# Sort of a graph kernel: the rows of a turn are staged one turn later, behind the placing of the next turn

## The edit

`place_turn` is cut in two. The first part (rank, flags, slots) keeps the name; the second, from the wait for the scatters of two turns before, is `stage_rows`. The calls are put one turn apart: placing of turn n + 1, then staging of turn n. `slot_at`, `spilled`, `spilled_bf` and the two small results in PSUM get two places each. The number and the sizes of the operations in a turn stay.

```diff
--- before.py
+++ after.py
@@ -286,9 +286,10 @@
         earlier = carve(2, QUAD * EDGE_LANES // 2).bitcast(BF16)[0:EDGE_LANES]
         ranks_of = carve(TURN, BLOCKS)[0:EDGE_LANES]
         stage_row = carve(2, TURN)[0:EDGE_LANES].bitcast(I32)
-        pair_rank, slot_at, spilled, list_at, shift = (carve(TURN)[0:EDGE_LANES] for _ in range(5))
+        pair_rank, list_at, shift = (carve(TURN)[0:EDGE_LANES] for _ in range(3))
+        slot_at, spilled = (carve(2, TURN)[0:EDGE_LANES] for _ in range(2))
         list_upto, list_new = carve(TURN), carve(TURN)
-        spilled_bf = carve(TURN // 2).bitcast(BF16)[0:EDGE_LANES]
+        spilled_bf = carve(2, TURN // 2).bitcast(BF16)[0:EDGE_LANES]
 
 
         list_rec = carve(2, LIST_COLS, REC)
@@ -405,8 +406,8 @@
         block_numbers = psum[:, 5 * BANK:5 * BANK + BLOCKS]
         lane_number = psum[0:BLOCKS, 5 * BANK + BLOCKS:5 * BANK + BLOCKS + 1]
         pair_counts = psum[0:BLOCKS, 4 * BANK:4 * BANK + QUAD_COLS]
-        list_ranks = psum[:, 7 * BANK:7 * BANK + TURN]
-        list_counts = psum[:, 7 * BANK + TURN:7 * BANK + 2 * TURN]
+        list_ranks = [psum[:, k * BANK:k * BANK + TURN] for k in (6, 7)]
+        list_counts = [psum[:, k * BANK + TURN:k * BANK + 2 * TURN] for k in (6, 7)]
         list_totals = psum[:, 0:QUAD_COLS]
         list_within, list_added = banks(1, 2), banks(3, 2)
         src_psum, dist_psum = psum[:, 0:SRC_CHUNKS * LANES], psum[:, 4 * BANK:4 * BANK + SRC_CHUNKS * LANES]
@@ -948,7 +949,7 @@
             step(v.engine_nop())
             mark_turn(0, 0, 16)
 
-            def place_turn(chain, j, s, first):
+            def place_turn(chain, j, s):
                 turn = 2 * j + s
                 at = bass.ds(turn * TURN, TURN)
                 for q in range(2):
@@ -967,33 +968,45 @@
                         src_marks[:, s, q * QUAD:(q + 1) * QUAD, :], ALU.mult))
                 chain.after(looked)
                 chain(v.tensor_reduce(pair_rank, ranks_of, AX, ALU.add))
-                v.tensor_scalar(spilled_bf, pair_rank, float(CAP), None, ALU.is_ge).then_inc(spilled_ready, 1)
-                v.tensor_scalar(spilled, pair_rank, float(CAP), None, ALU.is_ge)
+                v.tensor_scalar(spilled_bf[:, s, :], pair_rank, float(CAP), None, ALU.is_ge).then_inc(spilled_ready, 1)
+                v.tensor_scalar(spilled[:, s, :], pair_rank, float(CAP), None, ALU.is_ge)
                 chain(v.tensor_scalar(pair_rank, pair_rank, float(CAP), None, ALU.min))
-                chain(v.scalar_tensor_tensor(slot_at, pair_rank, float(SLOT_TILES), base_row[:, at], ALU.mult, ALU.add))
-
+                chain(v.scalar_tensor_tensor(slot_at[:, s, :], pair_rank, float(SLOT_TILES), base_row[:, at], ALU.mult,
+                                             ALU.add))
+
+            def stage_rows(chain, j, s, first):
+                turn = 2 * j + s
+                at = bass.ds(turn * TURN, TURN)
                 if not first:
                     dve.wait_ge(scatter_claimed[s], j)
                     dve.wait_ge(scattered[s], 16 * TURN * j)
                 v.tensor_copy(stage[:, s, :, 0].bitcast(I32), src_row[:, at])
                 dve.wait_ge(spilled_counted, turn + 1)
-                chain(v.tensor_copy(list_new, list_counts))
+                chain(v.tensor_copy(list_new, list_counts[s]))
                 chain(v.tensor_tensor_scan(list_upto, list_new, list_new, run_list[:, 0:1], ALU.add, ALU.max))
                 v.tensor_copy(run_list[:, :], list_upto[:, TURN - 1:TURN])
                 chain(v.tensor_tensor(list_at, list_upto[0:EDGE_LANES, :], list_new[0:EDGE_LANES, :], ALU.subtract))
-                chain(v.tensor_tensor(list_at, list_at, list_ranks[0:EDGE_LANES, :], ALU.add))
-                chain(v.scalar_tensor_tensor(shift, list_at, float(LIST_ROW), slot_at, ALU.add, ALU.subtract))
-                chain(v.tensor_tensor(shift, shift, spilled, ALU.mult))
-                v.tensor_tensor(stage_row[:, s, :], slot_at, shift, ALU.add).then_inc(rows_staged, 1)
+                chain(v.tensor_tensor(list_at, list_at, list_ranks[s][0:EDGE_LANES, :], ALU.add))
+                chain(v.scalar_tensor_tensor(shift, list_at, float(LIST_ROW), slot_at[:, s, :], ALU.add, ALU.subtract))
+                chain(v.tensor_tensor(shift, shift, spilled[:, s, :], ALU.mult))
+                v.tensor_tensor(stage_row[:, s, :], slot_at[:, s, :], shift, ALU.add).then_inc(rows_staged, 1)
 
             PLACE_STEPS = 2 * 11
-            for s in range(2):
-                place_turn(step, 0, s, True)
-            with dve.Fori(0, TURNS // 2 - 1, 1) as m:
+            place_turn(step, 0, 0)
+            place_turn(step, 0, 1)
+            stage_rows(step, 0, 0, True)
+            place_turn(step, 1, 0)
+            stage_rows(step, 0, 1, True)
+            place_turn(step, 1, 1)
+            stage_rows(step, 1, 0, False)
+            with dve.Fori(0, TURNS // 2 - 2, 1) as m:
                 token = step.enter(m, PLACE_STEPS)
-                for s in range(2):
-                    place_turn(step, m + 1, s, False)
-            step.leave(token, TURNS // 2 - 1)
+                place_turn(step, m + 2, 0)
+                stage_rows(step, m + 1, 1, False)
+                place_turn(step, m + 2, 1)
+                stage_rows(step, m + 2, 0, False)
+            step.leave(token, TURNS // 2 - 2)
+            stage_rows(step, TURNS // 2 - 1, 1, False)
 
 
             step(v.tensor_scalar(count_i[:, :], run_list[0:1, 0:1], float(LIST_TURN - 1), None, ALU.add))
@@ -1875,8 +1888,8 @@
                     pe.wait_ge(dst_turned_ready, turn + 2)
                     same_blocks(1 - s)
                     pe.wait_ge(spilled_ready, turn + 1)
-                    mm(list_ranks, before_bf[0:EDGE_LANES, :], spilled_bf, start=True, stop=True)
-                    mm(list_counts, ones_bf[0:EDGE_LANES, :], spilled_bf, start=True, stop=True
+                    mm(list_ranks[s], before_bf[0:EDGE_LANES, :], spilled_bf[:, s, :], start=True, stop=True)
+                    mm(list_counts[s], ones_bf[0:EDGE_LANES, :], spilled_bf[:, s, :], start=True, stop=True
                        ).then_inc(spilled_counted, 1)
 
             pe.wait_ge(list_numbered, 1)
```

## What the kernel has to compute

```python
def _max_cut_grad(x, src, dst, edge_weight, num_nodes):
    msg = x[src] * edge_weight[:, None]
    return jax.ops.segment_sum(msg, dst, num_segments=num_nodes)
...
# 12500 nodes x 32 features, 200000 edges
h = jnp.maximum(_layernorm(x, axis=-1), 0.0)
x = x + _L0_gnn_ref(h, edge_index, edge_weight, ...)   # 8 + 4 layers, each one _max_cut_grad and one dense
h = jnp.maximum(_layernorm(x, axis=-1), 0.0)
x = x + _L1_gnn_ref(h, edge_weight, edge_attr_3, edge_index, ...)   # a convolution over the same edges
```

## Baseline

| | |
|---|---|
| time, median of 3 runs (lowest to highest) | 12216.39 us (12202.88 to 12220.63) |
| profiled execution, its time and span | 12179.6 us, 12177.9 us |
| VectorE busy over the span | 9369.5 us (77%) |
| GpSimd busy over the span | 5125.9 us (42%) |
| TensorE matmul busy over the span | 7756.9 us (64%) |
| ScalarE busy over the span | 3134.8 us (26%) |
| the sort's turns, first and last start of line 980 | 169.9 us, 2634.1 us |
| granted TensorE clock in the sort | 1.00 |

### Its profile

The page is one execution under the profiler, slowest core; times in us unless marked ns, Lnnn a source line. Parts: engine busy times, 40 slices in busy tenths (PEclk is TensorE's granted clock), DMA queues, the critical chain, the costliest instruction groups (busy, mean ns, idle before and its releaser), DMA issues.

```text
span 12177.9 us, 344970 instructions
## 1 busy us (share of the span) xinstructions
PE 7756.9 (64%) x130026; PEld 5117.4 (42%) x130039; DVE 9369.5 (77%) x19419; ACT 3134.8 (26%) x7975; POOL 5125.9 (42%) x5783
## 2 busy tenths in 40 slices
PE   2444444430067887787787788778577777777773
PEld 1333333320056666666666666666322222222221
DVE  7666666654777777777777776777899999999995
ACT  0000000003722222222222212222344444444431
POOL 2666666650021121121122112112487777777771
PEclk9999999997588898898898899889655555555655
DMA  4000001014764564464464455456121222222221
GB/s 159 21 21 21 21 21 21 21 25 176 282 189 148 156 185 144 145 195 141 146 198 138 146 178 166 152 154 195 44 36 34 37 34 37 34 36 35 37 33 17
DMA packets 717801, 1210.30 MB, mean 99 GB/s; under 512 B 176136, under 2 KB 338731, under 8 KB 713491
## 3 DMA queue, kind: packets, MB, share of 16 engines
q1 hardware_dynamic: 433940, 1057.96, 27.2%
q0 software_dynamic: 146832, 68.64, 5.3%
q10 hardware_dynamic: 136012, 67.95, 2.3%
HBM read 1051.25 MB, written 140.48 MB: 98 GB/s over the span
## 4 chain that ended last, share of the span: by engine, by line
PE 32%; DVE 20%; issue 19%; DMA 3%; POOL 2%; DVEq 1%; ACT 0%; another core or an unknown queue 0%; SPq 0%; POOLq 0%; ACTq 0%
PE psum L1926 12%; PE psum L1958 9%; PE psum L1941 6%; DVE space L1438 3%; DVE space L1472 2%; DMA space<-src_rows 2%; DVE space L1434 2%; PE psum L2033 2%; DVE space L1406 2%; PE psum L2003 2%; DVE space L1483 1%; DVE space L1416 1%; DVE space L1476 1%; PE psum L2018 1%; POOL space L786 1%
## 5 line engine op out<-in xcount | busy, mean ns | idle before, releaser
L786 POOL DMA_INDIRECT space<-feature_table,space x2000 | 2420.5, 1210 | 615.6 <-issue 615.3
L713 POOL TENSOR_TENSOR claim_out<-claim_in 128x1 f32<-128x1 f32 x1199 | 240.0, 200 | 5471.8 <-DMA table<-space 2520.5
L1926 PE MATMUL psum<-space 128*32 128x125 fp8e4 x72000 | 1649.6, 223 | 506.8 <-issue 464.7
L1137 DVE TENSOR_TENSOR space<-psum,space 128x320 f32<-128x320 f32 x2400 | 1067.2, 486 | 1050.2 <-PE psum L1941 1041.0
L2049 PE MATMUL psum<-w_mix,space 64*128 64x448 f32 x4144 | 1842.3, 986 | 0.0
L1621 ACT ACTIVATE space<-psum 128x375 f32<-128x375 f32 x2400 | 925.9, 435 | 3199.4 <-PE psum L1926 3168.9
L722 POOL DMA_INDIRECT slots<-space x1568 | 1506.9, 961 | 450.0 <-issue 424.9
L1926 PEld LDWEIGHTS psum<-space 128*32 128x32 bf16 x72000 | 1176.5, 97 | 969.3 <-issue 964.0
L1958 PE MATMUL psum<-space 128*128 128x96 bf16 x24000 | 1254.2, 205 | 66.0 <-issue 38.4
L1958 PEld LDWEIGHTS psum<-space 128*128 128x128 fp8e4 x24000 | 1083.5, 96 | 205.2 <-issue 77.6
L1866 PE MATMUL psum<-space 128*128 128x100 bf16 x1568 | 295.2, 278 | 1267.4 <-DVE space L956 1059.9
(11 more groups left out here) (278 smaller groups left out, 12180.9 us busy)
## 6 DMA issues: line engine op xcount, KB each, us to landing
space<-marks SPq DMA_DIRECT2D x2400, 320.0 KB
space<-src_rows SPq DMA_DIRECT2D x102, 640.0 KB, 4.8
marks<-space SPq DMA_DIRECT2D x100, 640.0 KB, 3.2
space<-distances ACTq DMA_DIRECT2D x200, 320.0 KB
space<-block_ids SPq DMA_DIRECT2D x198, 200.0 KB
slots<-space SPq DMA_DIRECT2D x82, 448.0 KB, 8.6
space<-feature_table,space POOLq DMA_INDIRECT x2072
slots<-space POOLq DMA_INDIRECT x1608, 2.1
```

The source lines that it names most:

```text
L786: g.indirect_dma_start(out=gathered_rows[0:SLOTS, half, t, :], out_offset=None, in_=feature_table, in_offset=bass.IndirectOffsetOnAxis(ap= ...
L1137: v.tensor_tensor(row[:, half, :], slots_of_unit[:, half, :], slot_w[:, bass.ds(at * UNIT_TILES + k * HALF_TILES, HALF_TILES)].rearrange(" ...
L1926: last = mm(pair_picked[D * g:D * (g + 1), bank, (s - s0) * PICK_COLS:(s - s0 + 1) * PICK_COLS], parts[:, q * SRC_PER_TILE + s, c, :], cel ...
```

## A guess before measuring

The sort's turn was taken as a chain of engines handing to each other, with GpSimd as floor. A cycle of 6.2 plus 5.5 us for 12.66 saves 0.9 us over 195 turns: 12,040 us, 8 in 10 between 11,760 and 12,230.

## On the chip

Change in run time: +3.3%.

The changed kernel took 12603.45 us (12578.97 to 12621.75, 8 runs), the kernel before 12199.85 us beside it: a ratio of 1.0332, with a 95% interval of 1.0317 to 1.0347. The profiled executions span 12555.9 and 12177.9 us, 378 us apart. The last rows of the sort are handed over at 3010.7 us instead of 2635.5 us, 375 us later, so 375 of the 378 us arose in the sort. The turn grew from 12.64 to 14.52 us.

The account below looks back on a forecast made before the run.

Parts of the forecast that it names:

- VectorE's wait before the spill counts: In the sort, VectorE's 3.4 us a turn between lines 978 and 980, which placing the next turn should cover.
- GpSimd is the floor: In the sort, GpSimd's eight scatters with their claim need 10.2 us a turn; if it binds, about 11,760 us.
- The cycle: In the sort, line 970 to ScalarE's copy end, 6.2 us, then line 1866 to 970, 5.5 us: 11.7 us for 12.66.
- The 0.9 us to be gained: Gain a turn in the sort, from 12.66 to 11.7 us; over 195 turns some 175 us.
- The way to a slower kernel: In the sort, late starts wait on running scatters; GpSimd idles some 2 us longer a turn: about 12,600 us; slower 0.21.

## Looking back

### Why the prediction was wrong

The main cause: in the sort TensorE's completions come late by semaphore once a burst of GpSimd's scatters has run for 5 to 6 us (2.8 to 4.0 us on average in the kernel before, 0.01 us without the scatters), and the new order puts the handing over of finished rows behind work that needs those completions. GpSimd waits 4.3 us a turn for rows instead of 2.5 us, the turn takes 14.5 us instead of 12.6 us, and over the sort GpSimd's wait for rows grew by 375 us, of 378 us between the profiled executions. Three facts show it. Without the scatters both orders take the same 8.72 us a turn, with TensorE's signals on time. With eight additions of 1.68 us on GpSimd in place of a turn's scatters the signals are on time too, and GpSimd waits 0.9 us a turn. And with the scatters, staging the rows in the middle of the next placing, ahead of its wait for TensorE, brought the kernel from 3.3% to 1.0% over the kernel before.

- "VectorE's wait before the spill counts will be covered by placing" held to the letter: 3.4 us a turn became 0.0. It moved to the wait for the looked-up counts, 5.3 us a turn.
- "GpSimd is the floor, at about 10.2 us a turn" held as far as its scatters go: 10.0 us a turn before and after. It was never reached, as GpSimd stood idle longer.
- "The cycle is then 6.2 us from line 970 to the end of ScalarE's copy plus 5.5 us, 11.7 us" is the step that failed. I saw that this copy started late, took the lateness for a fixed stretch after TensorE's matmuls, and added it. In the kernel before it looks fixed: the late counts for ScalarE come 4.1 to 4.4 us after their matmuls in eight cases of ten. But it grows with the scatters that run beside it. In the changed kernel GpSimd's scatters run in bursts of sixteen, not eight, and the late counts come 10.1 us late in the median, up to 15.7 us. In one turn the copy started 13.7 us after TensorE's matmuls for it were recorded (2407.30 to 2420.97). So the cycle that I closed over VectorE, TensorE and ScalarE has GpSimd in it: instead of 11.7 us it took 14.5 us, and without scatters 8.72 us. The 0.9 us to be gained also came from holding the 11.7 us of one turn against the mean turn; that one turn, from line 1866 to the next (2402.90 to 2415.24), took 12.3 us, which leaves 0.7 us.
- The way to a slower kernel that I named was this: the late starts wait for something of GpSimd's running scatters, and rows handed over only after the next placing leave GpSimd idle some 2 us longer a turn, which gives 12,600 us. It is what happened: 1.8 us and 12603.45 us. I gave a slower kernel 0.21, though the timeline before had it: in some turns the copy of the spill counts began within 0.2 us of the end of GpSimd's last scatter (2412.65 and 2412.45), and ScalarE was released late like VectorE. VectorE's reading of the looked-up counts (line 964), a round trip to TensorE too, waited only 23.3 us in 158 times, so a round trip alone should not cost 3.4 us.
- The extra buffers had no part: with them, in the old order, the ratio to the kernel before was 0.9998.
- Nor is ScalarE's own wait for landed scatters the cause (4.0 us a turn after). With it moved behind the copies of the next counts the kernel took 12711.46 us, slower than the change alone; I had expected 12,500 to 12,650 us, and why it is slower stays open.

What stays open: whether TensorE's matmuls themselves or only their signals are late, and by what path the scatters do it. Indirect DMAs alone are not enough. In the convolution of the same kernel GpSimd runs bursts of 40 of them back to back, 60 us long, that gather rows from DRAM; of TensorE's signals there, the 696 whose matmul ended over 6 us into a burst were 0.23 us late on average, and 2.2 us at most. What sets the sort's scatters apart from these gathers wasn't tried.

The loads of block ids by the SP queue fall into every turn, and in the kernel before they end shortly before the lateness begins (1500.9 and 1501.7 us in one turn). They aren't enough by themselves, since they run also in the kernels without scatters. Nor does the lateness begin with them: with the rows staged in the middle of the next placing, 135 signals had a matmul that ended 6 to 8 us into a burst and over 6 us after a load's end, and all were late, by 5.1 us on average; of the 205 that came in the first 3 us of a burst and within 3 us after a load, 5% were late. Whether the loads are needed as well is open, as leaving them out wasn't tried.

### What to carry to other kernels

An idle stretch whose releaser the profile can't name is not yet a wait for the engine named in the code: before covering it, see what else ends or runs at that moment. When work is moved to cover a wait, look at who is fed by what is delayed: here the fed engine, GpSimd, was the one with the longest work of a turn, and finished rows stood for up to 22 us (2407.48 to 2429.39) behind a placing that couldn't go on. Hand over what is finished first; put only work ahead of it that waits for nobody.

### What the runs showed of the hardware

- TensorE's completions were late, by semaphore, beside GpSimd's scatters in the kernel before: the counts for ScalarE by 2.8 us on average, the spill counts by 4.0 us. Without the scatters both were 0.01 us late. Eight additions a turn on GpSimd in their place, of 1.68 us each, left them at 0.01 us. Signals whose matmul ended in the first 5 us of a burst were mostly on time (20 of 563 late), those from 6 us on all late (474 of 474). VectorE's and ScalarE's signals were on time beside the scatters.
- GpSimd's 40 indirect gathers back to back in the convolution left TensorE's signals 0.23 us late on average.
- VectorE's long operations hardly changed beside the scatters: its marks (128 x 800 bf16) took 983 ns with them and 980 ns without. Two short ones, in the kernel before, did: the copy of 128 x 8 int32 took 204 ns with them and 175 ns without, the first spill flags (128 x 8 bf16) 223 and 171 ns. TensorE's 100 x 100 matmuls are recorded with 285 ns in both, but the profile models their ends.
- The Trainium skill, in "SBUF — State Buffer", section "Who interferes with whom", says: "DMA never contends with a compute engine." By that rule TensorE's completions would be as prompt beside the scatters as without them. This case's trace agrees for VectorE's long operations (983 and 980 ns) and differs in TensorE's completions, which were 2.8 to 4.0 us late on average beside the scatters. The measurement decides here.
- ScalarE, waiting for a scatter to land, went on 2.2 us after its start: the last of its eight began at 2409.83, and ScalarE started at 2412.07 (in the changed kernel).
